# SwiGLU stage of a fused transformer block: f_alpha * out_b added on ScalarE in mid-tile, and one vector instruction for each output bank

## The chip, the cores and the metric

The kernel runs on one core of a Trainium2 chip. The metric is the device time of one execution in microseconds (us), as the median of several runs; lower is better. A core has a matrix engine (TensorE, PE in the profile, its weight loads shown apart as PEld), a vector engine (VectorE, DVE), a scalar engine (ScalarE, ACT), GpSimd (POOL) and an engine that issues DMAs (SyncE, SP). They run side by side and wait for each other on semaphores.

## What is computed

The reference works on x of 8 x 512 tokens with 512 features, in float32:

```python
x = x + a_alpha * attention(ada_rmsnorm(x, ...))                  # stage A, 16 heads
f_alpha = (t @ ffn_alpha_w.T)[:, None, :]
x = x + f_alpha * (silu(n @ gate_w.T) * (n @ hidden_w.T) @ out_w.T + out_b)   # stage B, n = ada_rmsnorm(x)
u = (x * (scale * rsqrt(mean(x * x) + EPS))) @ up_w.T             # stage C
h = val * gelu(gate)                                              # the halves of u
x = quantised(h) @ ternary(down_w).T + x
```

The hidden width of stages B and C is 2048. `f_alpha` depends on the batch and the feature, `out_b` on the feature alone.

## The kernel before

The program is written engine by engine, in an order laid out by hand, with a semaphore for each hand-over; nothing is scheduled by a tool. It runs stage A for all 8 batches, then stage B, then stage C, and passes x through device memory in between (`x1`, `x2`). A tile is one batch: 512 tokens in the free dimension, the features in 4 blocks of 128 partitions (`KT` = 4). Almost all matmuls work on values split in two parts, high and low, so that each product takes three matmuls.

Stage B, the place of the change, works through 16 hidden blocks of 128 (`JT` = 16) a tile. Step j has, on each engine:

- PE: `gate_up(j)` (12 matmuls of 128x512 into bank 0), `value_up(j)` (12 into bank 1, after `s_mul` says that VectorE has read bank 1 for step j-1), then `out_product(j-1)` (12 into the four output banks `Y_BANK`). In the first step of a tile there is no `out_product`, so a tile begins with gate 0, value 0, gate 1, value 1 (48 matmuls in a row), and only then writes the output banks again (line 749: a wait for `s_y`).
- ACT: the high part of the next step's weights (`split_up_hi`, L705), Silu of bank 0 (L732), the high part of the down weights (L759), and of the product (L763).
- DVE: the low part of the next weights (`split_up_lo`, L709), the product of bank 1 with Silu's result (`prod`, L771, which sets `s_mul`), and the low parts L775 and L778.
- Beside steps 10 to 15 the norm of the next tile is worked out: sums on PE after step 10 (L250), a Newton iteration on POOL, a broadcast on PE (L287), and so on to L300, L305 and L309. POOL also squares and sums the tile after that (L236, L244) as soon as its x has landed, which is at about the border between two tiles.

At the end of a tile DVE waits for the last `out_product` (`s_O`) and evacuates the four output banks, two instructions a bank: L841 writes `ytmp = (bank + out_b) * f_alpha`, L844 adds `ytmp` to the residual `xr`, which was loaded early in the tile. Each waits for the one before (`s_y`, `s_xo`). Behind these eight instructions on DVE stands `prod` of the next tile's step 0. SP stores `xr` once `s_xo` is full, and then loads the next `xr`; before stage C it goes on with the loads of the down weights `rawD` (L1110), which wait for the same `s_xo`.

The tiles' borders in stage B stand at 1125, 1260, 1394, 1531, 1665, 1800 and 1936 us of the span, and the border to stage C at 2068 us. Stage C has borders of its own, with another evacuation (L1018, L1021), which keeps its two instructions.

Of the kernel before, what the change touches and what calls it, by code (L numbers as in the profile page):

```python
# [21 lines left out]
B, L, D, HD, NH, DH, CD = 8, 512, 512, 2048, 16, 32, 128  # L22
KT = D // 128
# [15 lines left out]
A_G, A_B, A_A, F_G, F_B, F_A, C_G, ZERO = range(8)  # L39
# [15 lines left out]
def at_least(eng, semaphore, value):  # L55

    if not (isinstance(value, int) and value <= 0):
        eng.wait_ge(semaphore, value)


def build(nc, x, wA, wB, wC, wD, modw, cond, outb, out):
# [5 lines left out]
    with ctx:  # L67
        base = (nc.sbuf_base + 63) // 64 * 64

        def place(name, shape, dt, at):  # L70

            return nc.alloc_sbuf_tensor_at(name, shape, dt, offset=base + at)

        def sem(name):
            return ctx.enter_context(nc.semaphore(name))
# [15 lines left out]
        wmean = place("wmean", [128, 4], F, SM + 2720)  # L91
        nrm = place("nrm", [128, 4, KT], F, SM + 2784)
        three_halves = place("three_halves", [128, KT], F, SM + 2848)
        h = place("h", [128, 2, 2, KT, L], R, H)
        xn = place("xn", [128, KT, L], F, 128 * KB)
        xr = place("xr", [128, KT, L], F, 136 * KB)
# [102 lines left out]
        s_O = sem("s_O")  # L199
        s_y = sem("s_y")  # L200
        s_xo = sem("s_xo")
        s_ab = sem("s_ab")
        s_wm = sem("s_wm")
        s_wc = sem("s_wc")
# [19 lines left out]
        def mod(b, which, kt):  # L224

            return mods[:, b, which * KT + kt:which * KT + kt + 1]
# [518 lines left out]
        def pe_B_step(pe, s, p, par, j0=False, after0=False, t=None):  # L745
            gate_up(pe, s, p, par)
            value_up(pe, s, p, par)
            if after0:
                at_least(pe, s_y, KT * t)
            if not j0:  # L750
                out_product(pe, s - 1, 1 - p, after0, False)

# [56 lines left out]
        def act_B(act_, t, par, nxt, b_next, gamma, beta):  # L809
            T, s = B + t, JT * t  # L810
            act_B_step(act_, s, 0, 0, j0=True)
            act_B_step(act_, s + 1, 1, 1)
            with act_.Fori(1, 5) as jj:
                for p in range(2):
                    act_B_step(act_, s + 2 * jj + p, 2 * jj + p, p)
            for j in range(10, JT):
                act_B_step(act_, s + j, j, j % 2, nxt=nxt if j == JT - 1 else None)
                norm_act(act_, T + 1, 1 - par, j, b_next, gamma, beta)
                if j == 11:
                    act_.wait_ge(s_d2, 16 * (t + 1))  # L820
                    act_.activation(flat(rawD2), flat(rawD2), ACT.Abs,
                                    accum_out=wsum[:, t:t + 1] if isinstance(t, int) else wsum[:, bass.ds(t, 1)]
                                    ).then_inc(s_ab, 1)

        def dve_B(dve, t, par, nxt):
            T, s = B + t, JT * t
            dve_B_step(dve, s, 0, 0)
            dve_B_step(dve, s + 1, 1, 1)
            with dve.Fori(1, 5) as jj:
                for p in range(2):  # L830
                    dve_B_step(dve, s + 2 * jj + p, 2 * jj + p, p)
            for j in range(10, JT):
                dve_B_step(dve, s + j, j, j % 2, nxt=nxt if j == JT - 1 else None)
                if j == 10:
                    norm_start(dve, T + 1, N_BANK)
            split_up_lo(dve, s + JT + 1, 1, 1, nxt[0])
            dve.wait_ge(s_O, s + JT)
            dve.wait_ge(s_xr, 16 * (T + 1))
            for m in range(KT):
                at_least(dve, s_xo, KT * t + m)  # L840
                dve.tensor_scalar(ytmp[:, :], bank[Y_BANK[m]][:, :], bo[:, m:m + 1], mod(t, F_A, m),  # L841
                                  ALU.add, ALU.mult).then_inc(s_y, 1)
                dve.wait_ge(s_y, KT * t + m + 1)
                dve.tensor_tensor(xr[:, m], xr[:, m], ytmp[:, :], ALU.add).then_inc(s_xo, 1)  # L844

        def sp_B(sp, t, following, first=False, last=False):
            T = B + t
# [21 lines left out]
        def down(pe, t, j, slot, first=False, last=False):  # L869

            pe.wait_ge(s_q, JT * t + j + 1)
            if first:
                pe.wait_ge(s_y, KT * (B + t))
            for m in range(KT):
                mm = pe.matmul(bank[Y_BANK[m]][:, :], wdq[:, j, 128 * m:128 * m + 128], q[:, slot],  # L875
                               start=first, stop=last)
            mm.then_inc(s_D, 1)
# [50 lines left out]
        def act_C(act_, t, par, prev=True, cur=True, norm=True):  # L928
            T, s = 2 * B + t, JT * (B + t)

            def step(j, p, j0=False, end=False, jp=None):
                if not cur:
                    return
                if not end:
                    split_up_hi(act_, s + j + 1, j + 1, 1 - p, rawC, s_wC)
                elif norm:
                    split_up_hi(act_, s + j + 1, 0, 1 - p, rawC, s_wC)
                at_least(act_, s_am, JT * t + j - (0 if j0 else 1))
                activate(act_, s + j, p, j0, ACT.Gelu)
                act_.wait_ge(s_mul, s + j + 1)  # L940
                act_.activation(act[:, p], block(j, par) if jp is None else jp, ACT.Abs).then_inc(s_abs, 1)  # L941

            step(0, 0, j0=True)
            step(1, 1)
            if prev:
                act_.wait_ge(s_bf, t)
                act_.wait_ge(s_y, KT * (B + t - 1))
                act_.activation(fac[:, :], bank[N_BANK][:, :], ACT.Copy).then_inc(s_fc, 1)
            if cur:
                with act_.Fori(0, 2) as i:  # L950
                    for r in range(4):
                        step(4 * i + (2 + r), r % 2, jp=hid[:, 4 * i + r])
            for j in range(10, JT):
                step(j, j % 2, end=(j == JT - 1))
                if norm:
                    norm_act(act_, T + 1, 1 - par, j, t + 1, C_G, ZERO)

        def dve_C(dve, t, par, prev=True, cur=True, norm=True):
# [51 lines left out]
            def output():  # L1010

                dve.wait_ge(s_D, JT * t)
                dve.wait_ge(s_xr, 16 * T)
                dve.wait_ge(s_fc, t)
                for m in range(KT):
                    n = KT * (B + t - 1) + m + 1
                    dve.wait_ge(s_xo, n - 1)
                    dve.tensor_tensor(ytmp[:, :], bank[Y_BANK[m]][:, :], fac[:, :],  # L1018
                                      ALU.mult).then_inc(s_y, 1)
                    dve.wait_ge(s_y, n)  # L1020
                    dve.tensor_tensor(xr[:, m], xr[:, m], ytmp[:, :], ALU.add).then_inc(s_xo, 1)  # L1021

            def weights_mean():
# [257 lines left out]
        def _(dve):  # L1281
# [24 lines left out]
            dve.tensor_copy(to[:, A_A * KT:C_G * KT], src[:, A_A * KT:C_G * KT]).then_inc(s_modv, 1)  # L1306
            dve.tensor_scalar(to[:, C_G * KT:], src[:, C_G * KT:], 1.0, None, ALU.add).then_inc(s_modv, 1)
            dve.wait_ge(s_modv, 3)
            weights_lo(3)
            for which in range(2):  # L1310
                stage_lo(dve, JOBS_FIRST, 0, 1, which, which + 3)
# [56 lines left out]
```

## Time and profile before

| | |
|---|---|
| median of 3 runs | 2964.1 us (2959.5 to 2965.1) |
| span of the profiled execution | 2967.3 us |
| PE busy | 2870.6 us (97%) |
| DVE busy | 1684.1 us (57%) |
| ACT busy | 1384.6 us (47%) |
| POOL busy | 558.1 us (19%) |
| mean granted TensorE clock | 0.988 of full |

The profile gives no other time for its execution than the span from the first to the last instruction, 2967.3 us, which is 3.2 us above the median of the runs. PE's busy share says that it sets the time; what is to be found out is where in stage B it stands still. The ends of matmuls are modelled, so a row of back-to-back matmuls is best measured from start to start.

### The profile page before, as it was taken

The page shows a single profiled execution, that of the slowest core. Times are in us where ns is not written, and L with a number is a line of the kernel's source. Part 1 is how long each engine was busy: PE and PEld are TensorE (multiplying, and loading weights), DVE is VectorE, ACT ScalarE, POOL GpSimd, SP SyncE. Part 2 cuts the span into 40 slices and gives each one's busy share as a digit, 9 for nine tenths or more (in the row PEclk, how much of TensorE's full clock was granted, in tenths as well). Part 3 has the DMA queues.
Part 4 walks back from the last instruction along what each step waited for, and adds up shares of the span by engine and source line. Part 5 has one row for each costly group of instructions (what it writes and reads, how often), then busy time and mean ns, then how long its engine had stood idle before and what let it go on. Part 6 is the DMA issues. An engine that isn't in the chain of part 4 may idle for free.

```text
span 2967.3 us, 44908 instructions
## 1 busy us (share of the span) xinstructions
PE 2870.6 (97%) x14776; PEld 2205.7 (74%) x14826; DVE 1684.1 (57%) x2486; ACT 1384.6 (47%) x2592; POOL 558.1 (19%) x666
## 2 busy tenths in 40 slices
PE   7999999999999999999999999999999999999997
PEld 5677676776776788887888888888777777767774
DVE  4756757557567435444353534444666666566566
ACT  4856757658568433433343433434343333333331
POOL 2211211112112011203030212213022213113100
PEclk9999999999999999999999999999999999999999
DMA  5323324233234401000010101031101011011001
GB/s 167 79 72 79 86 72 97 70 92 79 72 79 137 155 0 50 15 35 30 20 49 0 49 0 49 0 134 50 57 36 43 1 43 43 0 43 43 0 29 43
DMA packets 51770, 163.22 MB, mean 55 GB/s; under 512 B 8608, under 2 KB 8608, under 8 KB 41888
## 3 DMA queue, kind: packets, MB, share of 16 engines
q1 hardware_dynamic: 51616, 161.26, 17.6%
q8 instruction: 86, 1.41, 0.2%
q14 instruction: 68, 0.56, 0.1%
HBM read 85.73 MB, written 25.17 MB: 37 GB/s over the span
## 4 chain that ended last, share of the span: by engine, by line
PE 78%; issue 13%; DVE 4%; POOL 3%; ACT 1%; DMA 0%; DVEq 0%; POOLq 0%; ACTq 0%; SPq 0%
PE bank L715 33%; PE bank L741 11%; PE bank L427 7%; PE bank L404 5%; PE bank L349 5%; PE bank L458 5%; PE bank L364 3%; PE bank L508 3%; PE bank L875 2%; DVE xr L844 1%; POOL ss L244 1%; PE bank L287 1%; DVE ytmp L841 1%; PE bank L250 1%; POOL sq L236 0%
## 5 line engine op out<-in xcount | busy, mean ns | idle before, releaser
L715 PE MATMUL bank<-h,up 128*128 128x512 f32 x6144 | 1477.8, 396 | 28.4 <-DVE hid L968 15.0
L715 PEld LDWEIGHTS bank<-h,up 128*128 128x128 f32 x6144 | 1156.1, 189 | 297.8 <-DVE hid L968 19.0
L409 DVE TENSOR_REDUCE negmax<-bank 128x1 f32<-128x512 f32 x512 | 351.5, 688 | 147.2 <-PE bank L404 134.0
L420 ACT ACTIVATE P<-bank,negmax 128x512 f32<-128x512 f32 x512 | 351.9, 688 | 146.6 <-DVE negmax L409 143.7
L732 ACT ACTIVATE act<-bank 128x512 f32<-128x512 f32 x256 | 152.5, 596 | 480.6 <-PE bank L715 461.6
L741 PE MATMUL bank<-hidden,dn 128*128 128x512 f32 x1536 | 367.8, 389 | 0.0
L771 DVE TENSOR_TENSOR prod<-bank,act 128x512 f32<-128x512 f32 x128 | 88.5, 691 | 459.1 <-PE bank L715 459.1
L427 PE MATMUL bank<-ident,P 128*128 128x128 f32 x2048 | 315.2, 277 | 20.9 <-ACT PT L439 20.0
L741 PEld LDWEIGHTS bank<-hidden,dn 128*128 128x128 f32 x1536 | 288.6, 188 | 60.0
L427 PEld LDWEIGHTS bank<-ident,P 128*128 128x128 f32 x2048 | 258.0, 143 | 79.3 <-ACT PT L439 20.9
L274 POOL TENSOR_TENSOR nrm<-nrm 128x4 f32<-128x4 f32 x72 | 29.9, 415 | 1491.7 <-DVE nrm L264 1488.0
L941 ACT ACTIVATE act<-hid 128x512 f32 (+1 forms) x128 | 80.9, 632 | 403.8 <-DVE hid L968 403.8
L404 PE MATMUL bank<-QK 96*128 96x512 f32 x512 | 232.5, 455 | 0.2 <-ACT P L420 0.2
L763 ACT ACTIVATE hidden<-prod 128x512 fp32r<-128x512 f32 x128 | 80.9, 632 | 308.0 <-DVE prod L771 308.0
L349 PE MATMUL bank<-h,wq 128*128 128x512 f32 x720 | 223.2, 422 | 0.0
L709 DVE TENSOR_TENSOR up<-rawB,up 128x1024 fp32r<-128x1024 f32 x128 | 165.7, 1294 | 94.9 <-ACT up L705 94.9
L968 DVE TENSOR_TENSOR hid<-bank,act 128x512 f32<-128x512 f32 (+1 forms) x128 | 88.1, 688 | 226.9 <-PE bank L715 196.4
L709 DVE TENSOR_TENSOR up<-rawC,up 128x1024 fp32r<-128x1024 f32 x128 | 167.6, 1309 | 71.1 <-ACT up L705 65.4
L439 ACT ACTIVATE PT<-bank 128x512 f32<-128x512 f32 x256 | 153.3, 599 | 76.2 <-PE bank L427 50.5
L441 DVE COPY PT<-bank 128x512 f32<-128x512 f32 x256 | 174.5, 682 | 12.4 <-PE bank L427 12.2
L404 PEld LDWEIGHTS bank<-QK 96*128 96x128 f32 x512 | 97.5, 191 | 103.3 <-issue 70.8
L309 POOL TENSOR_TENSOR h<-xn,h 128x512 fp32r<-128x512 f32 x92 | 118.9, 1292 | 282.3 <-ACT h L305 280.1
(108 smaller groups left out, 2901.0 us busy)
## 6 DMA issues: line engine op xcount, KB each, us to landing
QK<-stage SPq DMA_DIRECT2D x384, 128.0 KB, 2.3
xn<-x SPq DMA_DIRECT2D x24, 1024.0 KB, 4.9
xr<-x SPq DMA_DIRECT2D x24, 1024.0 KB, 4.8
x<-xr SPq DMA_DIRECT2D x16, 1024.0 KB, 4.0
rawB<-wB SPq DMA_DIRECT2D x16, 768.0 KB, 5.8
rawC<-wC SPq DMA_DIRECT2D x16, 512.0 KB, 3.7
out<-xr SPq DMA_DIRECT2D x7, 1024.0 KB, 3.9
rawD<-wD SPq DMA_DIRECT2D x8, 512.0 KB, 5.8
```

The lines of the kernel that those rows point to most:

```text
L349: mm = pe.matmul(bank[PJ_BANK[i]][:, :], wq[:, a, which, kt, 128 * FEATS[g]:128 * FEATS[g] + 128], h[:, 0, c, kt], start=(k == 0), stop=(k ...
L404: pe.matmul(bank[S_BANK[n % 3]][:, :], QK[:, g % 2, 0, hh, 128 * qt:128 * qt + 128], QK[:, g % 2, 1, hh], start=True, stop=True).then_inc( ...
L409: dve.reduce_max(negmax[:, n:n + 1], bank[S_BANK[n % 3]][:, :], AX.X, negate=True).then_inc(s_nm, 1)
L420: act_.activation(P[:, n % 4], bank[S_BANK[n % 3]][:, :], ACT.Exp, bias=negmax[:, n:n + 1], accum_out=sums[:, n // UN % 2, c:c + 1]).then_ ...
L427: mm = pe.transpose(bank[T_BANK[n % 2]][:, 128 * kt:128 * kt + 128], P[:, n % 4, 128 * kt:128 * kt + 128], ident[:, :])
L439: eng.activation(to, src, ACT.Copy).then_inc(s_evA, 1)
L441: eng.tensor_copy(to, src).then_inc(s_evV, 1)
L458: mm = pe.matmul(bank[PV_BANK][32 * hh:32 * hh + 32, 256 * (k % 2):256 * (k % 2) + 256], V[:, kt, c:c + DH], PT[(4 * k + hh) % PTS][:, kt] ...
L709: dve.tensor_tensor(up[:, p, 1], raw[:, j, 0:2 * D], up[:, p, 0], ALU.subtract).then_inc(s_ul, 1)
L715: mm = pe.matmul(bank[to][:, :], up[:, p, a, D * half + 128 * kt:D * half + 128 * kt + 128], h[:, par, c, kt], start=(k == 0), stop=(k == 11))
L732: act_.activation(act[:, p], bank[G_BANK][:, :], func).then_inc(s_act, 1)
L741: mm = pe.matmul(bank[Y_BANK[m]][:, :], dn[:, p, a, 128 * m:128 * m + 128], hidden[:, p, c], start=(first and k == 0), stop=(last and k == 2))
```

## The change

A new small tensor `fbias` holds `f_alpha * out_b` for all batches; DVE works it out once at the start of the kernel, from `mods` and `bo`, in one instruction of 128x32. In every tile of stage B, after its step 10, ACT waits for the load of `xr` (`s_xr`) and for `fbias` (`s_modv`), and adds `fbias` to the four blocks of `xr` in place (four Identity activations of 128x512 with a bias per partition), each counted on the new semaphore `s_xb`. At the end of the tile DVE waits for `s_xb` too, and evacuates each bank by one `scalar_tensor_tensor`: `xr = bank * f_alpha + xr`. The four no longer wait for each other. Where PE and ACT waited for `s_y`, the reading of the banks into `ytmp`, they wait for `s_xo`, the writing of `xr`. Stage C's own `s_y` counts from zero.

```diff
+        fbias = place("fbias", [128, B, KT], F, SM + 2880)
...
             if after0:
-                at_least(pe, s_y, KT * t)
+                at_least(pe, s_xo, KT * t)
...
                 norm_act(act_, T + 1, 1 - par, j, b_next, gamma, beta)
+                if j == 10:
+                    act_.wait_ge(s_xr, 16 * (T + 1))
+                    act_.wait_ge(s_modv, 4)
+                    for m in range(KT):
+                        act_.activation(xr[:, m], xr[:, m], ACT.Identity,
+                                        bias=fbias[:, t, m:m + 1]).then_inc(s_xb, 1)
...
             dve.wait_ge(s_xr, 16 * (T + 1))
+            dve.wait_ge(s_xb, KT * (t + 1))
             for m in range(KT):
-                at_least(dve, s_xo, KT * t + m)
-                dve.tensor_scalar(ytmp[:, :], bank[Y_BANK[m]][:, :], bo[:, m:m + 1], mod(t, F_A, m),
-                                  ALU.add, ALU.mult).then_inc(s_y, 1)
-                dve.wait_ge(s_y, KT * t + m + 1)
-                dve.tensor_tensor(xr[:, m], xr[:, m], ytmp[:, :], ALU.add).then_inc(s_xo, 1)
+                dve.scalar_tensor_tensor(out=xr[:, m], in0=bank[Y_BANK[m]][:, :], scalar=mod(t, F_A, m),
+                                         in1=xr[:, m], op0=ALU.mult, op1=ALU.add).then_inc(s_xo, 1)
...
             if first:
-                pe.wait_ge(s_y, KT * (B + t))
+                pe.wait_ge(s_xo, KT * (B + t))
...
-                act_.wait_ge(s_y, KT * (B + t - 1))
+                act_.wait_ge(s_xo, KT * (B + t - 1))
...
+            dve.tensor_tensor(fbias[:, :, :], mods[:, :, F_A * KT:F_A * KT + KT],
+                              bo[:, :].rearrange("p (o m) -> p o m", o=1).to_broadcast([128, B, KT]),
+                              ALU.mult).then_inc(s_modv, 1)
```

DVE at the border between two tiles of stage B, before. The first row belongs to the old tile, the last is step 0 of the next; `bank` is an output bank in L841 and bank 1 in L771, `up` the split weights.

```order
L709 TENSOR_TENSOR up<-rawB,up 128x1024 [waits s_uh]
L838 REGISTER_ALU [waits s_O]
L58 REGISTER_ALU [waits s_xr]
L841 ISA [waits s_xo]
L841 TENSOR_SCALAR ytmp<-bank,bo,mods 128x512
L843 REGISTER_ALU
L844 TENSOR_TENSOR xr<-xr,ytmp 128x512 [waits s_y]
...
L844 TENSOR_TENSOR xr<-xr,ytmp 128x512 [waits s_y]
L769 ISA
L771 TENSOR_TENSOR prod<-bank,act 128x512 [waits s_U,s_act]
```

The same place on DVE in the change (its lines are numbered some higher: L711 is L709 of before, L773 is L771):

```order
L711 TENSOR_TENSOR up<-rawB,up 128x1024 [waits s_uh]
L846 REGISTER_ALU [waits s_O]
L847 ISA [waits s_xr]
L849 ISA [waits s_xb]
L849 SCALAR_TENSOR_TENSOR xr<-bank,mods,xr 128x512
...
L849 SCALAR_TENSOR_TENSOR xr<-bank,mods,xr 128x512
L771 ISA
L773 TENSOR_TENSOR prod<-bank,act 128x512 [waits s_U,s_act]
```

Between the weights' split and `prod` stand four computing instructions without a wait among them, where there were eight in a chain of waits.

ACT from the end of step 10 to the first half of step 11, before (`hidden` ends step 10, `up` are the weights of step 12):

```order
L763 ACTIVATE hidden<-prod 128x512 [waits s_mul]
L705 ACTIVATE up<-rawB 128x1024 [waits s_U,s_wB0]
L730 REGISTER_ALU
L732 ACTIVATE act<-bank 128x512 [waits s_mul,s_G]
L759 ACTIVATE dn<-rawB 128x512 [waits s_O]
```

And in the change:

```order
L765 ACTIVATE hidden<-prod 128x512 [waits s_mul]
L822 ISA
L825 ISA [waits s_modv,s_xr]
L825 ACTIVATE xr<-xr,fbias 128x512
...
L825 ACTIVATE xr<-xr,fbias 128x512
L707 ACTIVATE up<-rawB 128x1024 [waits s_U,s_wB0]
L732 REGISTER_ALU
L734 ACTIVATE act<-bank 128x512 [waits s_mul,s_G]
```

The four additions stand ahead of the weights' split for step 12 and all that follows on ACT; the order of the rest is as it was, and PE's, POOL's and SP's orders are untouched.

## Rows read from the trace of the kernel before

**Rows 1.** Page, busy time of each engine over the span, share, instructions
```profile
PE 2870.6 (97%) x14776; PEld 2205.7 (74%) x14826; DVE 1684.1 (57%) x2486; ACT 1384.6 (47%) x2592; POOL 558.1 (19%) x666
```
**Rows 2.** Waits: engine, line <- releaser: us in total, times, longest
```profile
PE bank L715 <- DVE prod L771: 10.8, 6, 1.9
```
**Rows 3.** Timeline of PE, first and seventh border: start, us, what, [idle before]
```profile
1125.46 8.32 PE L715 MATMUL bank<-h,up 128*128 128x512 f32 x36
1135.51 3.02 PE L715 MATMUL bank<-h,up 128*128 128x512 f32 x12 [1.73 <-DVE prod L771]
...
1138.36 2.88 PE L741 MATMUL bank<-hidden,dn 128*128 128x512 f32 x12
...
1935.77 11.04 PE L715 MATMUL bank<-h,up 128*128 128x512 f32 x48
1946.65 2.88 PE L741 MATMUL bank<-hidden,dn 128*128 128x512 f32 x12
```
**Rows 4.** Timeline of PE, third border
```profile
1394.34 8.32 PE L715 MATMUL bank<-h,up 128*128 128x512 f32 x36
1404.52 4.61 PE L715 MATMUL bank<-h,up 128*128 128x512 f32 x12 [1.86 <-DVE prod L771]
1408.97 1.31 PE L741 MATMUL bank<-hidden,dn 128*128 128x512 f32 x5
```
**Rows 5.** Stretch, engines' busy time (instructions), granted clock, DMA share, GB/s
```profile
1404.50:1407.00 2.50, 2.48 (x6) 1.99 (x7) 2.30 (x3) 1.63 (x3) 0.00 (x0) 0.55 0.94 390
```
**Rows 6.** Timeline of DVE and ACT, first border
```profile
1125.98 0.81 DVE L841 TENSOR_SCALAR ytmp<-bank,bo,mods 128x512 f32<-128x512 f32 x1 [1.38 <-PE bank L741]
...
1131.16 1.06 ACT L705 ACTIVATE up<-rawB 128x1024 fp32r<-128x1024 f32 x1 [1.66 <-PE bank L715]
...
1134.77 0.68 DVE L771 TENSOR_TENSOR prod<-bank,act 128x512 f32<-128x512 f32 x1
```
**Rows 7.** Timeline of POOL and DVE, seventh border
```profile
1941.93 1.75 POOL L244 TENSOR_TENSOR ss<-ss,sq 128x512 f32<-128x512 f32 x1
1942.44 0.68 DVE L771 TENSOR_TENSOR prod<-bank,act 128x512 f32<-128x512 f32 x1
```
**Rows 8.** Lines 844 and 647 alone: times, ns min/median/max, first and last start
```profile
L844 DVE TENSOR_TENSOR xr<-xr,ytmp x32: 691/845/1834, 1126.8 to 2074.3; 128x512 f32<-128x512 f32 x32
```
```profile
L647 DVE SCALAR_TENSOR_TENSOR xr<-bank,mods,xr x32: 750/751/754, 167.2 to 993.2; 128x512 f32<-128x512 f32 x32
```
**Rows 9.** Timeline of PE, border to stage C
```profile
2071.05 11.15 PE L715 MATMUL bank<-h,up 128*128 128x512 f32 x48
2083.05 3.01 PE L715 MATMUL bank<-h,up 128*128 128x512 f32 x12 [0.85 <-DVE hid L968]
2086.22 9.13 PE L715 MATMUL bank<-h,up 128*128 128x512 f32 x39 [0.16 <-issue]
```
**Rows 10.** Timeline of SP and DVE there
```profile
2068.39 0.81 DVE L841 TENSOR_SCALAR ytmp<-bank,bo,mods 128x512 f32<-128x512 f32 x1 [1.08 <-PE bank L741]
...
2075.39 30.14 SPq L1110 DMA_DIRECT2D rawD<-wD  x8
...
2080.65 0.49 DVE L1038 TENSOR_SCALAR rawD<-rawD,wmean 128x512 f32<-128x512 f32 x1 [1.69 <-DMA rawD<-wD]
...
2082.31 0.68 DVE L968 TENSOR_TENSOR hid<-bank,act 128x512 f32<-128x512 f32 x1
```
**Rows 11.** Groups of instructions on ACT: count, busy us, mean ns, idle before
```profile
L763 ACT ACTIVATE hidden<-prod 128x512 fp32r<-128x512 f32 x128 | 80.9, 632 | 308.0 <-DVE prod L771 308.0
L300 ACT ACTIVATE xn<-xn,mods 128x512 f32<-128x512 f32 x96 | 77.8, 811 | 0.8 <-DVE xn L296 0.8
```
**Rows 12.** Timeline of ACT, DVE and PE at step 10 of the second tile
```profile
1213.33 1.04 ACT L705 ACTIVATE up<-rawB 128x1024 fp32r<-128x1024 f32 x1
...
1216.06 1.22 DVE L709 TENSOR_TENSOR up<-rawB,up 128x1024 fp32r<-128x1024 f32 x1
...
1224.09 6.05 PE L715 MATMUL bank<-h,up 128*128 128x512 f32 x24
```

More of the change, by code:

```diff
@@ L201, in build @@
         s_xo = sem("s_xo")
+        s_xb = sem("s_xb")
         s_ab = sem("s_ab")
@@ L1019, in output @@
                                       ALU.mult).then_inc(s_y, 1)
-                    dve.wait_ge(s_y, n)
+                    dve.wait_ge(s_y, n - KT * B)
                     dve.tensor_tensor(xr[:, m], xr[:, m], ytmp[:, :], ALU.add).then_inc(s_xo, 1)
```

## Prediction

> **What bounds the kernel now.** The page first: PE is busy for 2870.6 of 2967.3 us [rows 1], so only what PE waits for counts. DVE and ACT are busy for half of the time, and work moved between them is worth nothing in itself. The table of waits comes next: the change touches one wait of PE, `value_up` waiting for DVE's `prod`, six times, 10.8 us in total [rows 2]. Then the timeline of PE around the borders of stage B, measured from start to start. The seventh border shows what one costs without a wait: 48 matmuls from 1935.77 to 1946.65, 10.88 us, or 0.2267 each [rows 3]. At the first, 36 matmuls run, PE stands, 12 more follow, and `out_product` starts at 1138.36: 12.90 us from 1125.46, so 2.02 are lost [rows 3]. The timeline of DVE says to what: the last matmul of the old tile is done, DVE starts the evacuation at 1125.98, and reaches `prod` of step 0 at 1134.77, 8.79 us later [rows 6]. Bank 1 had been full since about 1131.16, when ACT was released by the same product [rows 6]. PE should have gone on at 1125.46 + 36 x 0.2267 = 1133.62, and went on at 1135.51, 0.74 us after the start of `prod`. At the seventh border `prod` stands at 1942.44, 6.67 us after PE's first matmul (at the first border 9.31), and PE does not stop [rows 3, 7]. So the evacuation makes the wait, by being some 2 us too long.
>
> **What the waits cost in all.** By the same subtraction the first, second, fourth and fifth borders lose 2.02, 2.02, 2.05 and 2.15 us (they look like [rows 3]). The third loses more: 14.63 us instead of 10.88, so 3.75 [rows 4]. There the 12 matmuls behind the wait take 4.45 us from start to start instead of 2.72, and the granted clock of the stretch is 0.55, near the lower level of 1.2 GHz, after PE had stood for 2 us [rows 4, 5]. The sixth has the same pattern, 3.63 us, and 0.15 more in the matmuls behind. Together 2.02 + 2.02 + 3.75 + 2.05 + 2.15 + 3.78 = 15.8 us, of which about 3.3 are the clock at two of six borders. The seventh loses nothing.
>
> The border to stage C loses by another way. `prod` of step 1 of stage C starts at 2082.31, behind the quantising of the down weights, which waits for `rawD` until 2080.65; SP issues that load at 2075.39, once the evacuation is complete [rows 10]. PE has 60 matmuls from 2071.05, due to end their issue at 2084.65; the next starts at 2086.22, so 1.57 us are lost [rows 9].
>
> **The change, part by part.** *Evacuation.* Eight instructions go, 8.79 us on DVE [rows 6]. Four `scalar_tensor_tensor` come, each with a bank, a scalar per partition and `xr`. The trace has this very form in stage A: L647, 751 ns with almost no spread [rows 8]. With some 0.1 us of pitch that is 4 x 0.85 = 3.4 us: DVE is free at 1129.4. `prod` of step 0 is then no longer held by DVE but by bank 1, and starts at about 1131.2, ending near 1131.9, 1.7 us before PE needs it. What is late next is checked in turn. ACT's split for step 2 stands at 1131.16 anyhow [rows 6], so DVE's low part for step 2 follows at about 1132.3, and the low parts of step 0 are done near 1135.2; `out_product` of step 0 is due at 1125.46 + 10.88 = 1136.34. Its new wait for `s_xo` ends at 1129.4, long before. I expect PE to run through, as at the seventh border: -15.8 us.
>
> *Contention.* L844 takes 691 ns at best and 1834 at worst, at two of four places at a stretched border, because POOL is at work there [rows 8]. L844 reads two tensors of SBUF. The new instruction reads one from a bank and one from SBUF, as `prod` does, and `prod` at 1942.44 took 0.68 us inside a POOL instruction of 1.75 [rows 7]. L647's rows were not taken beside the squaring on POOL, so its bounds are 0.75 and 1.83 us; I take 0.75, since operands decide by these rows, and not the operation. The Trainium skill, SBUF — State Buffer, section Who interferes with whom, says that a vector instruction with at most one SBUF input does not contend with GpSimd, and one with two contends with a GpSimd instruction that reads SBUF. By that rule the 1.83 falls out, and the time stays at the forecast; no row here shows the new instruction beside POOL's squares.
>
> *Border to stage C.* The evacuation started at 2068.39 there [rows 10], and `s_xo` is full at about 2071.8 instead of 2075.0, so `rawD` lands near 2077.4 instead of 2080.65 [rows 10]. DVE is then at the quantising at about 2078.2, held by its own list, and at `prod` of step 1 near 2080.1; PE needs it at 2071.05 + 48 x 0.2267 = 2081.93. The wait goes: -1.6 us, with bounds 0 and -1.6.
>
> *Additions on ACT.* Four Identity activations with a bias per partition and no scale. The nearest rows are the plain copy, 632 ns, and L300 with scale and bias per partition, 811 ns [rows 11]; four take 2.5 to 3.3 us a tile. The Trainium skill, ScalarE: Activation LUTs, section What ACT_TABLE_LOAD costs, puts an activation with one pointer operand at about 280 ns and 0.833 ns an element, so 0.71 us for 512, an estimate between these rows; the sum would be the same. They stand ahead of ACT's split for step 12, at 1213.33. It moves to 1216.6 at most, DVE's low part from 1216.06 to about 1217.9, done by 1219.2; PE needs these weights at 1224.09 [rows 12]. Hidden, with 4.9 us to spare, in all 8 tiles. The wait for `xr` asks for a load that was issued some 60 us earlier. Cost 0. If the cover were gone, each us past it would cost 8.
>
> *The rest.* `fbias` is one small vector instruction at the start, where DVE then idles for over 13 us before the first scores: 0. In stage C the waits for `s_xo` instead of `s_y` come 0.7 us later, but PE has by then waited for a `prod` that stands behind the whole evacuation on DVE: 0.
>
> **Sum.** -15.8 - 1.6 = -17.4 us against the span of 2967.3, so 2949.9; the median of the runs lies 3.2 us lower than the profiled execution, and I carry that over: 2964.1 - 17.4 = 2946.7, say 2947.
>
> **Rivals.**
>
> *The clock is not given back.* The 3.3 us at two borders hang on a clock that fell at two of six similar stops, so in other executions it may be none or more, and stage C has stops of its own at which it may fall instead. Then the gain is 12.5 + 1.6 = 14.1 us: 2950. Nothing speaks against it but that with PE running through there is no reason for it to fall in stage B.
>
> *Contention stretches the new instructions.* With 1.83 us each, DVE is free at 1133.3, PE goes on at 1134.0 instead of 1133.6, and with the restart about 0.55 us is lost at six borders: 17.4 - 3.3 = 14.1, and with the clock falling twice again 10.8. Time 2950 to 2953. Against it stands `prod` [rows 7].
>
> *The change does nothing that counts.* PE's wait would have to end by something else than the evacuation, such as ACT's part or POOL. Then 2964. The seventh border, where a shorter evacuation alone left no wait, speaks against it.
>
> *Slower: ACT holds the weights at step 10.* If the four additions (or their wait for `xr`) take I us, the low part of step 12's weights is ready at 1213.33 + I + 1.04 + 0.25 + 1.22, and PE waits if that passes 1224.09, so from I = 8.2 us. Then it costs 8 x (I - 8.2); past I = 10.4 it eats the whole gain, and with I = 12 the time is 2964 + 13 = 2977. That asks for additions of 3 us each against 0.81 [rows 11], or a load 60 us late.
>
> **How the numbers follow.** Forecast as worked out 0.66, clock not given back 0.16, contention 0.06, nothing 0.07, slower 0.05. A measurement of this kernel can tell about 0.2%, 6 us, from no change. The first three cases lie below 2958, so faster 0.88; same 0.07; slower 0.05. The range has to take in the forecast with the spread of the runs (2959.5 to 2965.1, so some 4 us to the low side), the clock case and the contention case: 2942 to 2955.
>
> **What would show it.** In the profile after: stage B's borders as unbroken rows of 48 matmuls, 10.88 us long, at all seven; the wait of `value_up` for L771 gone from the table; the new vector instruction near 750 ns in all 32, with no value of 1.8; the four activations at 0.63 to 0.81 us; no new wait of PE at steps 11 and 12; `rawD` issued at about 3.3 us after the evacuation's start; stage B shorter by some 17 us and stages A and C as long as before. The prediction is wrong if PE still stops at the borders (for the low parts of step 0, say), or if stage C gives the time back at its stops.

## Result and the profile after

The change takes 2947.3 us (median of 4 runs, 2946.6 to 2950.2) against 2962.9 us before (2959.5 to 2965.1): a ratio of 0.9949, 95% interval 0.9935 to 0.9964, 15.6 us less by the medians. In five further runs of the change and fifteen of before on one chip it was 2949.1 against 2963.6, 0.9947 (0.9933 to 0.9961). The ratios here and below are estimated from all runs of a comparison and are not the quotient of the two medians; they lie up to 0.0012 from it.

The page of the change, the table of waits, and the timeline of PE at the first border, for [rows 1 to 3] (L717 is L715 of before, L743 is L741, L974 is L968, L773 is L771):

```profile
PE 2859.6 (97%) x14776; PEld 2199.9 (75%) x14826; DVE 1645.5 (56%) x2455; ACT 1405.5 (48%) x2624; POOL 552.9 (19%) x666
```
```profile
PE bank L717 <- DVE hid L974: 14.0, 8, 1.9
```
```profile
1124.20 11.04 PE L717 MATMUL bank<-h,up 128*128 128x512 f32 x48
1135.08 2.88 PE L743 MATMUL bank<-hidden,dn 128*128 128x512 f32 x12
```

The wait for `prod` (six times, 10.8 us) is gone; the one for L974 that is left belongs to stage C. All seven borders inside stage B look like this one, 10.88 us from start to start, which only the seventh did before. The timeline of DVE, ACT and POOL there, for [rows 6]:

```profile
1124.73 2.73 DVE L849 SCALAR_TENSOR_TENSOR xr<-bank,mods,xr 128x512 f32<-128x512 f32 x4 [1.36 <-PE bank L743]
1125.71 1.04 POOL L238 TENSOR_TENSOR sq<-xn 128x512 f32<-128x512 f32 x1
...
1129.91 0.69 DVE L773 TENSOR_TENSOR prod<-bank,act 128x512 f32<-128x512 f32 x1 [2.45 <-PE bank L717]
```

DVE now idles for 2.45 us ahead of `prod` and waits for PE, where PE waited for DVE. The two new kinds of instruction, lines 849 and 825 alone (ns min/median/max), for [rows 8, 11]:

```profile
L849 DVE SCALAR_TENSOR_TENSOR xr<-bank,mods,xr x32: 740/742/752, 1124.7 to 2053.3; 128x512 f32<-128x512 f32 x32
```
```profile
L825 ACT ACTIVATE xr<-xr,fbias x32: 704/708/712, 1077.6 to 2006.4; 128x512 f32<-128x512 f32 x32
```

Where the spans differ, in us, with stage B from its first matmul to the first of stage C, and the number of borders (of six or seven stops in stage B) behind which the granted clock fell:

| profiled execution | start of B | stage B | stage C | span | clock fell in B |
|---|---|---|---|---|---|
| before | 993.0 | 1075.2 | 899.1 | 2967.3 | 2 |
| change | 991.8 | 1059.4 | 893.7 | 2944.8 | 0 (no stop) |
| change again | 993.1 | 1059.4 | 897.3 | 2949.8 | 0 (no stop) |
| ACT half alone | 992.2 | 1078.5 | 895.1 | 2965.8 | 4 |
| ACT half alone, again | 990.9 | 1078.7 | 898.1 | 2967.6 | 4 |
| before, four dummy activations | 992.4 | 1071.9 | 895.2 | 2959.5 | 0 |

The spans of the two first rows differ by 22.5 us, the medians by 15.6. Stage B gives 15.8. The rest is 1.3 in stage A, which the change doesn't touch, and 5.4 in stage C, where 1.6 is the border; two executions of the same changed kernel differ by just such amounts, 1.3 and 3.7 us. In stage C that is the granted clock: between 2120 and 2160 us it is 0.83 and then 0.91 in the slower of the two, and 1.00 in the other. In stage A 0.4 of the 1.3 us are there before the first matmul; the rest was not traced. The device time of the runs lies 1.8 us above their spans, so the profiled execution of before, with a span of 2967.3, took about 2969.1 us and was slower than all four runs that the 2962.9 come from.

### The profile page after: what moved, and what is told of

The parts are those of the page before. It is cut to its first block, busy times and chain, and to the rows that moved or that the text cites. A ratio compares the mean times of both kernels' runs of the same rounds, so it can differ in the third digit from the quotient of the medians.

```text
span 2944.8 us, 44940 instructions
## 1 busy us (share of the span) xinstructions
PE 2859.6 (97%) x14776; PEld 2199.9 (75%) x14826; DVE 1645.5 (56%) x2455; ACT 1405.5 (48%) x2624; POOL 552.9 (19%) x666
## 4 chain that ended last, share of the span: by engine, by line
PE 81%; issue 13%; POOL 3%; DVE 2%; ACT 1%; DMA 0%; POOLq 0%; DVEq 0%; ACTq 0%
PE bank L717 35%; PE bank L743 12%; PE bank L429 7%; PE bank L406 5%; PE bank L351 5%; PE bank L460 5%; PE bank L366 3%; PE bank L510 3%; PE bank L881 2%; POOL ss L246 1%; PE bank L289 1%; PE bank L252 1%; POOL sq L238 1%; PE bank L1208 0%; PE bank L470 0%
## 5 line engine op out<-in xcount | busy, mean ns | idle before, releaser
L717 PE MATMUL bank<-h,up 128*128 128x512 f32 x6144 | 1468.9, 395 | 17.3 <-DVE hid L974 14.0
L717 PEld LDWEIGHTS bank<-h,up 128*128 128x128 f32 x6144 | 1152.4, 188 | 281.6 <-issue 17.8
L743 PE MATMUL bank<-hidden,dn 128*128 128x512 f32 x1536 | 367.6, 389 | 0.0
L773 DVE TENSOR_TENSOR prod<-bank,act 128x512 f32<-128x512 f32 x128 | 88.5, 692 | 474.6 <-PE bank L717 474.6
L743 PEld LDWEIGHTS bank<-hidden,dn 128*128 128x128 f32 x1536 | 288.3, 188 | 59.8
L276 POOL TENSOR_TENSOR nrm<-nrm 128x4 f32<-128x4 f32 x72 | 22.6, 314 | 1478.4 <-DVE nrm L266 1474.6
L711 DVE TENSOR_TENSOR up<-rawB,up 128x1024 fp32r<-128x1024 f32 x128 | 167.1, 1306 | 103.0 <-ACT up L707 103.0
L974 DVE TENSOR_TENSOR hid<-bank,act 128x512 f32<-128x512 f32 (+1 forms) x128 | 88.1, 688 | 226.7 <-PE bank L717 196.3
L711 DVE TENSOR_TENSOR up<-rawC,up 128x1024 fp32r<-128x1024 f32 x128 | 167.3, 1307 | 71.8 <-ACT up L707 66.5
```

The costliest lines, as they stand in the source:

```text
L711: dve.tensor_tensor(up[:, p, 1], raw[:, j, 0:2 * D], up[:, p, 0], ALU.subtract).then_inc(s_ul, 1)
L717: mm = pe.matmul(bank[to][:, :], up[:, p, a, D * half + 128 * kt:D * half + 128 * kt + 128], h[:, par, c, kt], start=(k == 0), stop=(k == 11))
L743: mm = pe.matmul(bank[Y_BANK[m]][:, :], dn[:, p, a, 128 * m:128 * m + 128], hidden[:, p, c], start=(first and k == 0), stop=(last and k == 2))
```

## Experiments

**Each half alone.** The change once more, as a measure:

> The changed kernel once more, beside the kernel before on one chip, as the measure for the other three runs. In the first profile of the change stage B ran from 991.78 to 2051.14 us (1059.4 us; before 993.04 to 2068.19, 1075.2 us), and the seven borders were unbroken. Theory (PE's stops at the borders are gone and nothing else moved): stage B within 0.3 us of 1059.4 again, and the time 14 to 17.5 us below before, where the spread is the granted clock at the stops that before has in stage B. Rival (part of the 22.5 us by which the spans differed is something else that the change does): the difference is again above 20 us.

Measured 2949.1, ratio 0.9947 (0.9933 to 0.9961), 14.5 us; stage B 1059.36 us, the same to 0.01 us. The rival is out: what went beyond 17.5 us in the first pair of profiles is not the change's.

The DVE half alone:

```diff
-                if j == 10:
-                    act_.wait_ge(s_xr, 16 * (T + 1))
-                    act_.wait_ge(s_modv, 4)
-                    for m in range(KT):
-                        act_.activation(xr[:, m], xr[:, m], ACT.Identity,
-                                        bias=fbias[:, t, m:m + 1]).then_inc(s_xb, 1)
...
-            dve.wait_ge(s_xb, KT * (t + 1))
```

> The DVE half alone: one instruction a bank as in the change, and no additions on ACT; f_alpha * out_b is left out of the result. Theory: the same time as the change within 2 us and stage B within 0.3 us of 1059.4. Rival (the additions on ACT cost something that the gain covers): 3 us or more below the change, and a shorter stage B.

Measured 2946.8 (2945.0 to 2952.2), ratio 0.9947 (0.9933 to 0.9960), and stage B 1059.36 us: without the additions nothing is won. They are hidden.

The ACT half alone, with the evacuation in two instructions again:

```diff
-                dve.scalar_tensor_tensor(out=xr[:, m], in0=bank[Y_BANK[m]][:, :], scalar=mod(t, F_A, m),
-                                         in1=xr[:, m], op0=ALU.mult, op1=ALU.add).then_inc(s_xo, 1)
+                at_least(dve, s_xo, KT * t + m)
+                dve.tensor_scalar(ytmp[:, :], bank[Y_BANK[m]][:, :], mods[:, 0, ZERO * KT:ZERO * KT + 1], mod(t, F_A, m),
+                                  ALU.add, ALU.mult).then_inc(s_y, 1)
+                dve.wait_ge(s_y, KT * t + m + 1)
+                dve.tensor_tensor(xr[:, m], xr[:, m], ytmp[:, :], ALU.add).then_inc(s_xo, 1)
...
```

> The ACT half alone: the four additions stand on ACT after step 10 as in the change, and the evacuation goes back to two instructions through ytmp (bank plus a zero per partition, times f_alpha, then added to xr). Theory (the additions are hidden and the gain is DVE's alone): the time is that of before within 3 us, with the same stops of about 1.9 us at six borders, and no new wait of PE at steps 11 and 12. Rival (the additions cost something on PE's path, for instance by holding the weights of step 12): above before by 8 times what one costs, 4 us or more.

Measured 2968.9 over 11 runs, ratio 1.0020 (1.0011 to 1.0029), 5 us above before: more than the theory allowed, and the number of the rival, but not by its mechanism. The timeline of PE has the same stops, but four of six are followed by slow matmuls; one of them, with the granted clock of the stretch (engines' busy time, then clock, DMA share, GB/s):

```profile
1269.25 4.62 PE L717 MATMUL bank<-h,up 128*128 128x512 f32 x12 [1.80 <-DVE prod L773]
```
```profile
1269.20:1274.00 4.80, 4.75 (x14) 3.74 (x15) 2.35 (x4) 1.64 (x3) 0.00 (x0) 0.64 0.63 232
```

There was no wait at steps 11 and 12. To part ACT's work from the rest of this version, the kernel before got four activations that nothing reads:

```diff
+                if j == 10:
+                    for i in range(4):
+                        if i >= 2:
+                            act_.wait_ge(s_dm, 4 * t + i - 1)
+                        act_.activation(dump[:, i % 2], prod[:, 0], ACT.Identity,
+                                        bias=three_halves[:, 0:1]).then_inc(s_dm, 1)
```

> The kernel before, unchanged, with four more activations on ACT after step 10 of each tile (prod into unused space). It asks why the ACT half alone came out 5 us above before: in its profile the stops at the borders were as long as in before, but the granted clock fell behind four of six of them instead of two. Theory (ACT's work at step 10 is hidden, and how often the clock falls behind a stop of 2 us hangs on small shifts in time): the stops stay, there is no wait of PE at steps 11 and 12, and any difference to before is a multiple of 1.6 us in clock falls. Rival (ACT's additional work itself costs PE something): a stop or slower matmuls at steps 11 to 12, and about 5 us above before with the clock falling at two borders.

Measured 2962.7 over 11 runs, ratio 0.9994 (0.9985 to 1.0003). The six stops are there, and the clock stays up behind each, as at the second border:

```profile
1269.32 3.02 PE L717 MATMUL bank<-h,up 128*128 128x512 f32 x12 [1.71 <-DVE prod L773]
```

So ACT's work costs nothing that these runs can tell. A second profile of the ACT half alone:

> The ACT half alone, once more, for a second profile: how often does the granted clock fall behind the stops of 1.8 us at six borders of stage B? In the first profile it was four times, in before's profile twice, and with four dummy activations never. Theory (chance of each execution): another number than four. Rival (this version's timing makes it fall at four of them each time, which would be the 5 us by which all its runs lie above before): four again, or more.

2969.4, and again four falls, at the second, third, fourth and sixth border (in the first profile the second, third, fifth and sixth). Two profiles speak against my theory that the number is chance, and for its rival; which borders it meets does change. Four falls at 1.6 us instead of two are 3.2 us, nearly all of the 3.3 and 3.5 us by which stage B is longer than in the profile of before; the stops are longer by less than 0.1 us each. The mean granted clock says the same of the other runs: 0.987 to 0.989 in the 11 of this version, 0.989 to 0.992 in the 15 of before beside them. How many falls a usual execution of before has isn't known, since its one profile is of an execution slower than the runs around it. Why this order of instructions meets the fall more often, with stops of nearly the same length, stays open.

**What made the evacuation too long.** The kernel before with the sum left in the bank:

```diff
-                dve.tensor_scalar(ytmp[:, :], bank[Y_BANK[m]][:, :], bo[:, m:m + 1], mod(t, F_A, m),
+                dve.tensor_scalar(bank[Y_BANK[m]][:, :], bank[Y_BANK[m]][:, :], bo[:, m:m + 1], mod(t, F_A, m),
...
-                dve.tensor_tensor(xr[:, m], xr[:, m], ytmp[:, :], ALU.add).then_inc(s_xo, 1)
+                dve.tensor_tensor(xr[:, m], bank[Y_BANK[m]][:, :], xr[:, m], ALU.add).then_inc(s_xo, 1)
...
```

PE's two waits for `s_y` become waits for `s_xo` here, as in the change, since the banks are now read until L844.

> The kernel before with its eight instructions, but L841 writes its result back into the output bank, and L844 adds the bank to xr: the second instruction then reads one tensor of SBUF, not two. Theory 1 (the surplus of 2 us at a border came from the second instruction being held up by POOL at two of four places): all 32 second instructions take about 0.7 us and none 1.8, the evacuation takes 6.2 to 6.5 us instead of 8.8, PE does not stop at any border, and the time is that of the change, 14 to 17 us below before. Theory 2 (the number of instructions and the chain of waits between them make the evacuation too long, contention aside): the evacuation stays at 8 us or more, PE goes on stopping by 1 to 2 us, and the time is within 5 us of before.

Measured 2949.8, ratio 0.9948 (0.9934 to 0.9961), with all eight instructions in place. Line 844 alone:

```profile
L844 DVE TENSOR_TENSOR xr<-bank,xr x32: 691/691/693, 1126.6 to 2058.0; 128x512 f32<-128x512 f32 x32
```

The 1.83 us of [rows 8] are gone, `prod` starts 6.55 us after the evacuation does (8.79 before), and the borders in stage B are unbroken, 1059.35 us in all. The other half of the test leaves the operands and moves POOL:

```diff
                 for par in (1, 0):
+                    pool.wait_ge(s_O, 2 * JT * i + (JT * (1 - par) + 1))
                     pool_norm(pool, 2 * i + (B + 2 - par), par)
```

> The kernel before with all its eight evacuating instructions, where only POOL is moved: in stage B it begins the squares of the next x after the first out_product of a tile (one more wait, on s_O), some 15 us later, and not as soon as x has landed. Theory (POOL's squares beside L844 are the cause of the surplus): L844 takes 0.69 us in all places of the borders from the second to the seventh, the evacuation takes about 6.2 us, PE stops at no border inside stage B, and the time is 12 to 17 us below before, like the change. Rival (the bank operand of e1 helped by another way than by missing POOL): stops and time as before.

Measured 2951.1, ratio 0.9964 (0.9951 to 0.9978); stage B 1059.36 us; L844 reads two tensors of SBUF again, and is short:

```profile
L844 DVE TENSOR_TENSOR xr<-xr,ytmp x32: 691/692/879, 1124.7 to 2056.4; 128x512 f32<-128x512 f32 x32
```

The 0.88 us stands at the border to stage C, where POOL was not moved and PE's stop of 0.86 us stayed. The time is 10.3 us below before by the medians, 1.7 us less than the least that was expected, though stage B is as short as in the change. Beyond that stop of 0.86 us the rest was not traced. Theory 1 holds from both sides: two inputs in SBUF beside POOL's squares were the surplus. Eight instructions without it fit into the border.

Two inputs and POOL at work are not enough, though. At the seventh border of before, which loses nothing, POOL squares beside the same L844, and none takes over 0.86 us. Timelines of POOL and DVE in before, first border and seventh:

```profile
1128.50 1.29 POOL L244 TENSOR_TENSOR ss<-ss,sq 128x512 f32<-128x512 f32 x1
1128.52 1.82 DVE L844 TENSOR_TENSOR xr<-xr,ytmp 128x512 f32<-128x512 f32 x1
```
```profile
1938.56 0.69 DVE L844 TENSOR_TENSOR xr<-xr,ytmp 128x512 f32<-128x512 f32 x1
1938.66 1.75 POOL L244 TENSOR_TENSOR ss<-ss,sq 128x512 f32<-128x512 f32 x1
```

In all twelve places of 1.80 to 1.83 us L844 starts 0.01 to 0.03 us after POOL's L244. At the seventh border and the one to stage C, in four places, DVE starts first, by 0.1 us; there DVE takes 0.69 us and POOL 1.75 instead of 1.29. Where L844 meets only the last 0.3 us of a POOL instruction, it takes 0.82 to 0.89. In these rows the one that comes second is the one that is held, and two starts a tenth of a us apart decide whether a border loses 2 us or nothing. What puts DVE ahead at the seventh border was not tested.

**Dose on DVE and on ACT.** Ten instructions more on DVE behind the four:

```diff
+            for i in range(10):
+                dve.reduce_max(dump[:, i:i + 1], prod[:, 1], AX.X).then_inc(s_dm, 1)
```

> The change with 10 more instructions on DVE behind the four that evacuate (a maximum over prod, one SBUF tensor read, nothing of the result touched), so that DVE reaches prod of the next tile about as late as in the kernel before, though its evacuation is over after 2.7 us and POOL is not in its way. Theory (what cost time was only when DVE comes to prod of step 0): PE stops by 1.7 to 2.1 us at all seven borders, 12 to 15 us in all, the granted clock falls behind some of these stops at 1.6 us each, and the time is near that of before (within 6 us), though the banks are free early. Rival (the banks or the store of xr are what counted, or the clock falls for another reason): PE does not stop, or the clock stays up at all seven.

Measured 2972.1 over 11 runs, ratio 1.0025 (1.0016 to 1.0034). In stage B it went as the theory said but for the clock: seven stops, 12.6 us in all (1072.0 against 1059.4), and the clock at its upper level behind each. First border, then the first `prod` of a later tile in stage C, here and in the change:

```profile
1128.47 6.01 DVE L854 TENSOR_REDUCE dump<-prod 128x1 f32<-128x512 f32 x10
...
1135.14 2.14 PE L719 MATMUL bank<-h,up 128*128 128x512 f32 x8 [1.52 <-DVE prod L775]
```
```profile
2395.12 0.69 DVE L978 TENSOR_TENSOR hid<-bank,act 128x512 f32<-128x512 f32 x1 [5.45 <-issue]
```
```profile
2374.13 0.69 DVE L974 TENSOR_TENSOR hid<-bank,act 128x512 f32<-128x512 f32 x1 [2.50 <-issue]
```

The time is 8.2 us above before, past my bound of 6. The excess comes from stage C, 907.9 us against 893.7 and 897.3 in the change. At two borders there, DVE stands for 5.45 us where it waits for nothing that the profile shows, against 2.50 in the change; PE's stop grows from about 1.5 to 4.5 us, and its clock falls. Both are at the same place of the loop over tiles. That longer code in stage B does this to stage C was not tested.

Twelve activations more on ACT:

```diff
+                    for i in range(12):
+                        if i >= 4:
+                            act_.wait_ge(s_dm, 12 * t + i - 3)
+                        act_.activation(dump[:, i % 4], prod[:, 0], ACT.Identity,
+                                        bias=three_halves[:, 0:1]).then_inc(s_dm, 1)
...
+            dve.wait_ge(s_dm, 12 * (t + 1))
```

> The change with 12 more activations on ACT behind the four additions (Identity with a bias per partition, prod into unused space; the result is not touched). One takes 0.71 us and the next starts 0.61 us later, so all sixteen hold ACT for about 9.8 us. The prediction's rival said that PE waits from 8.2 us on, and 8 tiles times what passes it. Theory: PE stops at the weights of step 12 in all 8 tiles, by 1.5 to 2 us each, 12 to 16 us in all, and by up to 1.6 us more wherever the granted clock falls behind the stop; so the time is 12 to 29 us above the change. Rival (there is much more or less cover than the rows said): no stop there, time as the change; or stops of more than 3 us.

Measured 2958.2 over 10 runs, ratio 0.9978 (0.9968 to 0.9987), 9.1 us above the change, where the theory said 12 at least. Timelines of ACT, DVE and PE in the second tile:

```profile
1214.57 7.45 ACT L832 ACTIVATE dump<-prod,three_halves 128x512 f32<-128x512 f32 x12
```
```profile
1223.01 1.23 DVE L713 TENSOR_TENSOR up<-rawB,up 128x1024 fp32r<-128x1024 f32 x1 [8.07 <-ACT up L709]
```
```profile
1224.33 5.72 PE L719 MATMUL bank<-h,up 128*128 128x512 f32 x24 [0.89 <-DVE up L713]
```

The stop is where the rival put it, in all 8 tiles, but smaller: stage B is 9.0 us longer, 1.1 a tile, for 9.8 us on ACT (1212.12 to 1221.93). So it costs time from 8.7 us on, not 8.2, and the clock fell behind none of these stops. PE's first matmul of the step comes 1.45 us late; 0.3 of it comes back, since the 24 matmuls then take 5.72 us, and 6.05 without the stop.

**The same in stage C.** Left in the profile of the change are six stops of 1.85 us. Timelines of DVE and PE at one of them:

```profile
2169.27 1.76 DVE L983 TENSOR_TENSOR mx<-mx,act 128x512 f32<-128x512 f32 x1
...
2170.95 0.68 DVE L974 TENSOR_TENSOR hid<-bank,act 128x512 f32<-128x512 f32 x1
```
```profile
2171.68 3.01 PE L717 MATMUL bank<-h,up 128*128 128x512 f32 x12 [1.85 <-DVE hid L974]
```

First only the order, the maximum behind the product:

```diff
-            if cur:
+            if cur and not prev:
                 maximum(1, 1)
...
                 product(j, r % 2, jp)
+                if prev and isinstance(j, int) and j == 2:
+                    maximum(1, 1)
```

> The change, and in stage C (all tiles but the first) the maximum of block 1 on DVE moved behind the product of block 2. In the profile of the change PE stops 1.85 us at each of six borders of stage C (waiting for L974), where the maximum, which reads two tensors of SBUF, took 1.76 us beside POOL's squares instead of 0.68, right ahead of that product. Theory (the same mechanism as in stage B): the product starts 1.7 us earlier, the stops shrink to 0.2 us or less, 10 us in all, and the clock falls at the two borders where it fell go away: 8 to 13 us below the change. Rival (something else is as late there: the quantising, the weights of the next step): 0 to 4 us below.

Measured 2946.0, ratio 0.9928 (0.9915 to 0.9942), 3 us below the change by the medians, some 5 by the ratios: more the rival than the theory. The stop wandered, from 1.85 us to 0.40 and 1.02 with a maximum beside POOL in between; a tile of stage C went from 108.5 to 108.3 us. The other half of the theory held: the clock no longer falls at the two of these six borders where it fell. That is 3.2 us, against 1.6 from the six tiles.

```profile
2175.57 3.02 PE L717 MATMUL bank<-h,up 128*128 128x512 f32 x12 [0.40 <-DVE hid L974]
...
2180.49 5.68 PE L717 MATMUL bank<-h,up 128*128 128x512 f32 x24 [1.02 <-issue]
```

Then the cause, with POOL's squares two steps later:

```diff
                     pool.wait_ge(s_bf, 2 * i + (1 + par))
+                    pool.wait_ge(s_D, 2 * JT * i + (JT * par + 2))
                     pool_norm(pool, 2 * i + (2 * B + 2 + par), par)
```

> The change, and in stage C POOL begins the squares two steps later (one more wait, on s_D). At the borders of stage C the maximum L983 took 1.76 us beside POOL instead of 0.69, and L994 0.80 and 0.55 instead of 0.43, ahead of the product that PE waits 1.85 us for. Theory: these go back to their short times, the product starts some 1.6 us earlier, and the stop shrinks from 1.85 to 0.3 us at six borders: 9 us below the change, and 3 more where the clock no longer falls. Rival (the quantising of three blocks is the limit and contention a small part, or POOL collides later instead): 0 to 4 us below.

Measured 2933.7 (2932.8 to 2937.0), ratio 0.9906 (0.9891 to 0.9921). That is 27.8 us below before on its chip, where the change was 14.5 and 15.6 below, so 12 to 15 us below the change. The maximum at the same place, and PE behind it without a stop:

```profile
2169.29 0.68 DVE L983 TENSOR_TENSOR mx<-mx,act 128x512 f32<-128x512 f32 x1
...
2169.89 0.68 DVE L974 TENSOR_TENSOR hid<-bank,act 128x512 f32<-128x512 f32 x1
```
```profile
2167.41 6.25 PE L717 MATMUL bank<-h,up 128*128 128x512 f32 x24
2173.50 1.04 PE L881 MATMUL bank<-q,wdq 128*128 128x512 bf16 x4
```

A tile of stage C takes 106.6 us, 2.0 less, and the clock no longer falls at any of these six borders. Stage C takes 880.6 us, against 893.7 and 897.3 in the change. POOL still collides later in the tile (the maximum goes up to 1.76 us there too), where DVE has idle time. Both edits together:

> The change with both edits of stage C: the maximum behind the product of block 2, and POOL's squares two steps later. With the first alone the stop of 1.85 us became one of 0.40 and a second of 1.02 two steps on, where two maxima beside POOL (0.94 and 1.72 us) stood ahead of the weights. Theory: with POOL away both are 0.69, the second stop goes, and the six borders lose at most 0.3 us each: 10 to 14 us below the change and the fastest version here, about 2935. Rival (the stop wanders again to a third place): 2 to 6 us below the change.

Measured 2934.8, ratio 0.9901 (0.9886 to 0.9916): within the interval of the one edit. The reordering adds nothing that these runs can tell once POOL is away. One added wait on POOL, on top of the change, makes the fastest version here.

## Why the prediction was right, point by point

- **PE's stops and their cause.** Right. The sum of the six was 15.8 us, and stage B went from 1075.15 to 1059.36 us.
- **The new instruction.** Predicted 751 ns and a pitch of 0.85 us, 3.4 us for four. It took 742 ns, and the next started 0.66 us after the last: 2.73 us. The pitch of two instructions that wait for each other was the wrong row for four that don't. It cost nothing: `prod` started 5.71 us after PE's first matmul (predicted 5.74), held by bank 1.
- **Contention.** The price of 0.75 us was taken over 1.83, because operands decide. 32 of 32 lie between 740 and 752 ns, beside POOL's squares too, and the same operands freed L844 of its 1.83 us. The Trainium skill, SBUF — State Buffer, section Who interferes with whom, says that a vector instruction with at most one SBUF input does not contend with GpSimd, and that one with two contends with a GpSimd instruction that reads SBUF; these rows agree. The prediction put the 1.83 us down to POOL being at work, without asking why the seventh border, where POOL was at work too, had none of it: there DVE starts first.
- **Where the gain comes from.** Here the prediction was incomplete. It credited fewer instructions; two runs with all eight had the same unbroken stage B. What had to go was 1.1 us of contention at two of four places; fewer instructions was one way to avoid it.
- **Border to stage C.** Right: one row of matmuls from 2054.00, in place of 48 and a stop [rows 9]. `rawD` was issued 3.1 us after the evacuation's start (predicted 3.3), and the quantising started at 2061.21 without a wait for it [rows 10]. The two variants of before that kept eight instructions kept part of this stop: in the first, DVE waited for the load again, and PE for 0.62 us; in the second PE waited for 0.86. PE in the change, then DVE in the first of the two:

```profile
2054.00 36.31 PE L717 MATMUL bank<-h,up 128*128 128x512 f32 x159
```
```profile
2064.42 0.49 DVE L1038 TENSOR_SCALAR rawD<-rawD,wmean 128x512 f32<-128x512 f32 x1 [1.76 <-DMA rawD<-wD]
```

- **Additions on ACT.** 708 ns, between the bounds; the Trainium skill, ScalarE: Activation LUTs, section What ACT_TABLE_LOAD costs, gives an estimate of 0.71 us, and this trace agrees. The timelines of ACT and DVE at step 10 show the weights for step 12 2.5 us later on ACT and 0.8 on DVE, counted from the end of step 10, and no wait of PE behind them [rows 12]:

```profile
1210.05 2.55 ACT L825 ACTIVATE xr<-xr,fbias 128x512 f32<-128x512 f32 x4
1212.50 1.04 ACT L707 ACTIVATE up<-rawB 128x1024 fp32r<-128x1024 f32 x1
```
```profile
1213.58 1.22 DVE L711 TENSOR_TENSOR up<-rawB,up 128x1024 fp32r<-128x1024 f32 x1 [0.71 <-ACT up L707]
```

- **From the profile to the median.** 2946.7 was worked out and 2947.3 measured, partly by luck. The term of 3.3 us for the clock came from one execution of before that was slower than its runs; by the medians the gain is 14.5 to 15.6 us, between the 14.1 without that term and the 17.4 with it. Against the 15.6 the forecast gain was 1.8 too large, and its starting value of 2964.1 was 1.2 above the 2962.9 of the result, which hid most of it. The 3.2 us between profile and median also set a span against device times; like for like they were 5 us apart, which was the sign that this execution was not a usual one.
- **The rivals.** Contention on the new instructions, no effect, and ACT's hold all failed here, and the last showed itself at the dose, with its threshold at 8.7 us instead of 8.2. The rival that the clock is not given back can't be ruled out: how often it fell in the runs of before isn't known, and the measured gain is nearer to its 14.1 us than to 17.4.

## What to carry to other kernels

When one of the few critical instructions between two tiles sometimes takes over twice its shortest time, look at what GpSimd does in that moment, which of the two starts first, and how many of its inputs lie in SBUF: an operand left in a bank, or GpSimd's work started a few steps later, took the surplus away here, with eight instructions as with four. A stop of the matrix engine should be priced from start to start, and one execution's clock falls shouldn't be carried over to a median. Moving work to an idle engine is free up to a threshold that the rows let one work out; here it was within half a us.

## What the runs showed that I had not expected

- The granted clock falls behind some stops of 1.5 to 2 us and not behind others, at about 1.6 us for the next 12 matmuls (4.6 us instead of 3.0). It was 2 of 6 before, 4 of 6 twice in the ACT half alone, none of 6 with dummy activations, and none of 7 with ten instructions on DVE. The version with four falls was 5.3 us slower than before by the medians, though PE's work is the same, and each of its 11 runs lay 2.7 to 8.1 us above the median of before.
- Four `scalar_tensor_tensor` with no wait among them follow each other at 0.66 us though each is shown as 0.74, and four activations at 0.61 for 0.71.
- Code added to DVE's part of stage B went with a pause of DVE in stage C that grew from 2.5 to 5.5 us at two borders.
